# The first chunk's convolution kept on chip: products with diagonal matrices on PE and tap by tap sums on DVE, in place of a trip through DRAM

### Which function is being tuned?

```python
h = layernorm(x) @ W_fc1.T + b_fc1            # 4096 x 512
u, z = split(h @ W_in.T)                      # 4096 x 1024 each
u = sum(u_pad[:, k:k+L, :] * conv_w[:, k] for k in range(4)) + conv_b
u = silu(u)
dbc = u @ W_xproj.T                           # 64 wide
dt, B_ssm, C_ssm = split(dbc)
delta = softplus(dt @ W_dt.T + b_dt)
# for each channel d, state s:  h = exp(delta*A)*h + delta*u*B ;  y = sum_s h*C
y = (y + u * D) * silu(z)
out = x + (y @ W_out.T) @ W_fc2.T + b_fc2
```

### What was edited?

In chunk 0 only. The projected tiles stay in SBUF (`upre0`, now with 3 zero columns ahead of each tile); only the last 3 columns of each tile are stored to the scratch, for chunk 1. Channel tiles 0 to 3 are convolved on PE, as 4 products each with a 128x128 diagonal matrix of one tap's weights; ACT makes these 16 matrices in the setup stage, two in each turn of its loop. Tiles 4 to 7 are convolved on DVE in 4 passes each. All 8 weight folds move ahead of the layer norm's transposes (4 were among the convolutions). The small projection has a bank of its own (`bank_d`) and takes up each tile as its silu is done; the skip term of tiles 0 to 3 stands among the convolutions; two of chunk 0's first four softplus, and all four `delta_du` of POOL, move into the first steps of the scan.

```diff
+A_FIRST = [("fold", i) for i in range(CT)] + [("xln", 0), ("xln", 1),
+    ("in", 0), ("in", 4), ("conv", 0), ("in", 1), ("in", 5), ("conv", 1), ("in", 2), ("in", 6), ("skip0", 0), ("conv", 2),
+    ("in", 3), ("in", 7), ("skip0", 1), ("conv", 3), ("skip0", 2), ("skip0", 3),
+    ("dt", 0), ("dt", 1), ("c", 0), ("dt", 2), ("dt", 3)]
+SILU_FIRST = [0, 1, 4, 2, 5, 3, 6, 7]
...
+        diag = yT[:, 1].rearrange("p b c -> p (b c)")
...
-            sp.wait_ge(g0_closed, 2)
-            for i in range(CT):
-                sp.wait_ge(pre0_stored[i], 16)
-                for w in range(TAPS):
-                    sp.dma_start(taps0[i][w * CG:(w + 1) * CG, :, :],
-                                 pre_dram[i * P:(i + 1) * P, w:w + T].rearrange("(c j) t -> j c t", c=TAPS)).then_inc(taps0_landed[i], 16)
-                if i == 0:
-                    load_own(1)
+            sp.wait_ge(a_full, first_use("xln", FT - 1))
+            load_own(1)
...
# POOL, in the steps of the scan
+                            if first and x < G:
+                                delta_du(0, x)
...
-            for i in range(G):
-                delta_du(0, i)
...
# ACT
+                for e in range(2):
+                    nc.scalar.activation(diag[:, bass.ds((jp * 2 + e) * P, P)], ident[:], ACT.Copy,
+                                         scale=convw_c[:].rearrange("p i w -> p (i w)")[:, bass.ds(jp * 2 + e, 1)]).then_inc(diag_ready, 1)
...
+            def in_first(i):
+                src = take()
+                nc.scalar.activation(upre0[:, i, TAPS - 1:PRE], src[:], ACT.Identity, bias=bin_c[:, i:i + 1]).then_inc(a_free, 1)
+                if i == SILU_FIRST[-1]:
+                    wait_taken()
+                    act.dma_start(pre_dram[:, T:T + TAPS - 1].rearrange("(i p) w -> p i w", p=P), upre0[:, :, T:PRE]).then_inc(pre0_stored, 16)
...
+            def conv_first(i, use):
+                act.wait_ge(conv0_ready, i - G + 1)
+                act.wait_ge(silu_done, use - 1)
+                nc.scalar.activation(th[:], u[:, i, :], ACT.Tanh, bias=convb[:, i:i + 1], scale=0.5).then_inc(act_self, 1)
+                v = me.next()
+                nc.scalar.activation(u[:, i, :], u[:, i, :], ACT.Identity, bias=convb[:, i:i + 1], scale=0.5)
+                act.wait_ge(act_self, v)
+                nc.scalar.activation(th[:], th[:], ACT.Copy, bias=1.0).then_inc(tanh_ready, 1)
...
# PE
+            def conv_first(i):
+                wait_a(first_use("in", i))
+                dst = fill_a()
+                for w in range(TAPS):
+                    mm = nc.tensor.matmul(dst[:], diag[:, (i * TAPS + w) * P:(i * TAPS + w + 1) * P], upre0[:, i, w:w + T],
+                                          start=(w == 0), stop=(w == TAPS - 1))
+                mm.then_inc(a_full, 1)
+
+            def dbc_first(i):
+                pe.wait_ge(silu_done, SILU_FIRST.index(i) + 1)
+                mm = nc.tensor.matmul(bank_d[0][0:E, :], wx[:, i, :], u[:, i, :], start=(i == SILU_FIRST[0]), stop=(i == SILU_FIRST[-1]))
...
# PE's order for chunk 0
+            in_first(0)
+            in_first(4)
+            conv_first(0)
+            in_first(1)
+            in_first(5)
+            conv_first(1)
+            own_product(1, 0, bank_g01[1][0]).then_inc(g0_full, 1)
+            dbc_first(0)
+            in_first(2)
+            in_first(6)
+            skip_turn(0, 0, 0)
+            conv_first(2)
+            own_product(1, 1, bank_g01[1][1]).then_inc(g0_full, 1)
+            dbc_first(1)
+            dbc_first(4)
+            in_first(3)
+            in_first(7)
+            skip_turn(0, 0, 1)
+            conv_first(3)
+            dbc_first(2)
+            skip_turn(0, 0, 2)
+            dbc_first(5)
+            dbc_first(3)
+            dbc_first(6)
+            skip_turn(0, 0, 3)
+            dbc_first(7)
+            pe.wait_ge(dbc0_taken, 1)
+            dt_product(0)
...
# DVE
+            def conv_first(i):
+                dve.wait_ge(a_free, first_use("in", i) + A_BANKS)
+                for w in range(TAPS):
+                    src, scale = upre0[:, i, w:w + T], convw_c[:, i, w:w + 1]
+                    if w == 0:
+                        op = nc.vector.tensor_scalar(u[:, i, :], src, scale, None, ALU.mult)
+                    else:
+                        op = nc.vector.scalar_tensor_tensor(u[:, i, :], src, scale, u[:, i, :], ALU.mult, ALU.add)
...
```

More of the change, by code:

```diff
@@ L158, with first_use @@
 A_PER = len(A_USES)
+def first_use(name, i):
+    return A_SETUP + A_FIRST.index((name, i)) + 1
 def a_use(k, name, i, last=False):
@@ L203, in build @@
         convw = sb("convw", CT, TAPS)
+        convw_c = sb("convw_c", CT, TAPS)
         convb = sb("convb", CT)
@@ L245, in build @@
         wfc2T = big[:, 13312:14336].rearrange("p (m o) -> p m o", m=KT)
-        gnn_w = yT[:, 0, 0, :].rearrange("p (f o) -> p f o", f=FT)
-        bfc1 = yT[:, 0, 1, 0:KT]
+        gnn_w = xo[:, 0, 0:FT, :]
+        bfc1 = xo[:, 0, FT, 0:KT]
         rows = big2[:, :].rearrange("p (b n) -> p b n", b=2)
@@ L250, in build @@
         adj01 = [adj0, taps]
[L252 to L256, removed]
+        PRE = TAPS - 1 + T
+        upre0 = big2[:, 0:CT * PRE].rearrange("p (i t) -> p i t", t=PRE)
+        diag = yT[:, 1].rearrange("p b c -> p (b c)")
         fold = ud[:, 0:CG]
@@ L305, in build @@
         pre_stored = sem("pre_stored")
-        pre0_stored = [sem(f"pre0_stored{i}") for i in range(CT)]
-        taps0_landed = [sem(f"taps0_landed{i}") for i in range(CT)]
+        pre0_stored = sem("pre0_stored")
+        pad_zero = sem("pad_zero")
+        diag_ready = sem("diag_ready")
+        conv0_ready = sem("conv0_ready")
+        dbc0_full = sem("dbc0_full")
+        dbc0_taken = sem("dbc0_taken")
         taps_landed = sem("taps_landed")
@@ L330, in build @@
             (gnn_w, t["gnn_w"].rearrange("(f p) o -> p f o", p=P)),
-            (convw[:], t["conv_w"]), (convb[:], t["conv_b"]), (bdt[:], t["b_dt"]), (dpar[:], t["D"]),
+            (convw[:], t["conv_w"]), (convw_c[:], t["conv_wc"]), (convb[:], t["conv_b"]), (bdt[:], t["b_dt"]), (dpar[:], t["D"]),
             (amat[:], t["A_log"]),
@@ L342, in build @@
         ]
-        CONST_ALL = 16 * (len(CONSTS) + len(PADDED) + 1)
+        CONST_ALL = 16 * (len(CONSTS) + len(PADDED))
         @block.sync
@@ L352, in _ @@
                 sp.dma_start(dst, src).then_inc(const_landed, 16)
-            sp.dma_start(pre_dram[:, 0:TAPS - 1].rearrange("(i p) w -> p i w", p=P),
-                         state[:, 0:CT, 0:TAPS - 1]).then_inc(const_landed, 16)
             with sp.Fori(0, NJ // SETUP_SLOTS) as jp:
@@ L444, in _ @@
                 load_b(0, step)
+            sp.wait_ge(pre0_stored, 16)
             chunk(0, first=True)
@@ L506, in drive_of, with chunk @@
                                         ALU.mult).then_inc(drive_ready, 1)
-            def chunk(k, last=False):
+            def chunk(k, first=False, last=False):
                 for g in range(NG):
@@ L524, in chunk @@
                                 start_out(k + 1)
+            pool.wait_ge(rows_free, NJ + 2)
+            nc.gpsimd.memset(upre0[:, :, 0:TAPS - 1], 0.0).then_inc(pad_zero, 1)
             rstd_of(0)
             start_out(0)
-            for i in range(CT):
-                silu(u[:, i, :], i + 1)
-            for i in range(G):
-                delta_du(0, i)
-            chunk(0)
+            for n, i in enumerate(SILU_FIRST):
+                silu(u[:, i, :], n + 1)
+            chunk(0, first=True)
             with pool.Fori(1, NCH - 1) as k:
@@ L561, in _ @@
             a.per = SETUP_SLOTS * 3
+            act.wait_ge(pool_const, 6)
             with act.Fori(0, NJ // SETUP_SLOTS) as jp:
                 a.enter(jp)
+                for e in range(2):
+                    nc.scalar.activation(diag[:, bass.ds((jp * 2 + e) * P, P)], ident[:], ACT.Copy,
+                                         scale=convw_c[:].rearrange("p i w -> p (i w)")[:, bass.ds(jp * 2 + e, 1)]).then_inc(diag_ready, 1)
                 for b in range(SETUP_SLOTS):
@@ L582, in _ @@
                 act.wait_ge(xw_stored[b], 16 * (NJ // SETUP_SLOTS + 1))
-            act.wait_ge(dve_const, 4 + 4 * CT)
             me = Tally(4 * CT)
@@ L593, in xln_out, with skip_first, in_out @@
                                      ACT.Copy).then_inc(a_free, 1)
-            def in_out(k, i, first=False, first_store=False):
+            def in_first(i):
                 src = take()
-                pre = upre0[:, i, :] if first else upre[:]
-                if not (first or first_store):
+                nc.scalar.activation(upre0[:, i, TAPS - 1:PRE], src[:], ACT.Identity, bias=bin_c[:, i:i + 1]).then_inc(a_free, 1)
[10 more added lines that the diff above has]
+                nc.scalar.activation(th[:], th[:], ACT.Copy, bias=1.0).then_inc(tanh_ready, 1)
+            def skip_first(q):
+                act.wait_ge(silu_done, SILU_FIRST.index(q) + 1)
+                skip_term(0, q)
```

(110 more changed lines are left out.)

### What did one profiled run look like?

One profiled execution on the slowest core, in us unless ns is written; L12 is line 12 of the kernel. 1 busy time (PEld: TensorE's weight loads), 2 busy tenths in 40 slices (PEclk: granted clock), 3 DMA queues, 4 the chain that ended last, 5 costly groups with the idle time before them and its releaser, 6 DMA issues.

```text
span 2448.7 us, 39774 instructions
## 1 busy us (share of the span) xinstructions
PE 1944.9 (79%) x9256; PEld 1294.8 (53%) x9256; DVE 2199.4 (90%) x2532; ACT 1295.2 (53%) x2284; POOL 1675.4 (68%) x1394
## 2 busy tenths in 40 slices
PE   6998766988798869896989789886989676766666
PEld 5776524564565545553655455644555343434444
DVE  5688308999999989998999899999999999999997
ACT  0111146656565647555665656565656575556442
POOL 1111128878787869777887878786877797788763
PEclk9999988999899979997999889998999798878667
DMA  8999574771467235742666147714673045211110
GB/s 311 395 412 415 184 179 129 190 206 44 140 178 214 77 113 157 198 140 63 168 192 175 61 137 205 200 44 129 179 212 91 31 105 127 53 31 43 35 35 13
DMA packets 235426, 368.04 MB, mean 150 GB/s; under 512 B 27520, under 2 KB 147968, under 8 KB 230560
## 3 DMA queue, kind: packets, MB, share of 16 engines
q1 hardware_dynamic: 221088, 344.00, 47.4%
q10 hardware_dynamic: 14080, 21.24, 2.5%
HBM read 339.70 MB, written 25.44 MB: 149 GB/s over the span
## 4 chain that ended last, share of the span: by engine, by line
POOL 35%; issue 33%; DVE 6%; PE 2%; POOLq 1%; ACT 1%; DVEq 0%; ACTq 0%
POOL big L505 29%; POOL big L495 3%; DVE yT L1185 3%; POOL big L488 2%; DVE big L1175 2%; PE bank_t L956 1%; POOLq L504 1%; POOL xo L482 1%; PE bank_d L973 1%; ACT decay L672 0%; PE bank_a L927 0%; POOL big L490 0%; PE bank_g L875 0%; DVE big L1194 0%; POOL rstd L475 0%
## 5 line engine op out<-in xcount | busy, mean ns | idle before, releaser
L505 POOL TENSOR_TENSOR big<-big,bcast 128x512 f32<-128x512 f32 x1024 | 1299.7, 1279 | 424.3 <-DVE big L1175 417.9
L1175 DVE TENSOR_TENSOR_SCAN big<-decay,state,big 128x512 f32<-128x512 f32 x1024 | 1304.5, 1274 | 84.9 <-ACT decay L672 61.4
L672 ACT ACTIVATE decay<-big,amat 128x512 f32<-128x512 f32 x1024 | 704.1, 690 | 809.6 <-DVE big L1175 801.6
L956 PE MATMUL bank_t<-ident,big 128*128 128x128 f32 x4096 | 746.6, 312 | 413.0 <-DVE yT L1185 397.5
L956 PEld LDWEIGHTS bank_t<-ident,big 128*128 128x128 f32 x4096 | 512.6, 156 | 882.8 <-DVE yT L1185 712.6
L1185 DVE SCALAR_TENSOR_TENSOR yT<-bank_t,ccol,yT 128x512 f32<-128x512 f32 x1024 | 743.3, 726 | 1.7 <-PE bank_t L956 1.3
L875 PE MATMUL bank_g<-big,adj_r 128*128 128x256 f32 x1536 | 389.3, 388 | 0.0
L875 PEld LDWEIGHTS bank_g<-big,adj_r 128*128 128x128 f32 x1536 | 280.1, 195 | 52.9 <-issue 26.2
L902 PE MATMUL bank_a<-xlnT,win_c 128*128 (+1 forms) x512 | 291.4, 658 | 2.7 <-ACT big L612 1.7
L495 POOL TENSOR_TENSOR big<-big,th 128x512 f32<-128x512 f32 x128 | 163.1, 1274 | 52.5 <-ACT th L614 52.5
L467 POOL TENSOR_TENSOR ud<-ud,mhalf 128x1 f32<-128x1 f32 x32 | 17.6, 551 | 224.0 <-DVE ud L1112 224.0
(11 more groups left out here) (105 smaller groups left out, 1580.2 us busy)
## 6 DMA issues: line engine op xcount, KB each, us to landing
big<-in_adj SPq DMA_DIRECT2D x32, 2048.0 KB, 9.1
bcast<-b_scratch SPq DMA_DIRECT2D x256, 256.0 KB, 3.7
taps<-pre_scratch SPq DMA_DIRECT2D x228, 256.0 KB, 5.2
adj_r<-in_adjT SPq DMA_DIRECT2D x384, 128.0 KB, 3.0
big<-xw_scratch SPq DMA_DIRECT2D x384, 128.0 KB, 3.6
pre_scratch<-upre ACTq DMA_DIRECT2D x56, 256.0 KB, 5.2
adj_r<-in_adjT SPq DMA_DIRECT2D x32, 256.0 KB, 8.3
taps<-in_adjT SPq DMA_DIRECT2D x32, 256.0 KB, 9.1
```

The source lines that it names most:

```text
L505: nc.gpsimd.tensor_tensor(drive[:, unit % DRV_SLOTS, :], du[:, g * G + q, :], bcast[:, s % B_SLOTS, :], ALU.mult).then_inc(drive_ready, 1)
L672: nc.scalar.activation(decay[unit % DEC_SLOTS][:], delta[:, g * G + q, :], ACT.Exp, scale=amat[:, g * G + q, s:s + 1]).then_inc(decay_read ...
L956: mm = nc.tensor.transpose(bank_t[b % T_BANKS][:, q * P:(q + 1) * P], hbuf[:, s % 2, q, b * P:(b + 1) * P], ident[:])
L1175: nc.vector.tensor_tensor_scan(hbuf[:, s % 2, q, :], decay[unit % DEC_SLOTS][:], drive[:, unit % DRV_SLOTS, :], state[:, s, g * G + q:g * ...
```

### How fast was the old version?

| | before |
|---|---|
| median of 3 runs | 2450.97 us (2450.26 to 2450.98) |
| the profiled execution | 2450.53 us, span 2448.7 us |
| busy share of the span: PE, DVE, ACT, POOL | 79%, 90%, 53%, 68% |
| mean granted TensorE clock, of full speed | 0.889 |
| setup, span 10 to 285 us | DVE busy 191.5 us, DMA share 0.92 |
| stretch of chunk 0, 285 to 376 us | PE busy 61.2, DVE 5.9, ACT 40.9, POOL 25.7 us, DMA share 0.67 |
| scans, 376 to 2420 us | DVE busy 1990.6 of 2044 us |

### What was predicted before the run?

DVE, 97% busy outside chunk 0's stretch, bounds the kernel; the stretch is a chain. Its first scan comes 33 us earlier, the first state step only some 26, giving 2426 us, range 2418 to 2437.

### Did it help?

Run time went down by 1.3%.

The changed kernel takes 2419.3 us in the median of 5 runs (2417.96 to 2423.6), beside 2450.98 us for the kernel before (5 runs, 2450.26 to 2456.5). The ratio is 0.9873, 95% interval 0.9861 to 0.9886; of 2451 us that is 31 us, with 28 to 34 by the interval. The span of the profiled execution falls from 2448.7 to 2417.5 us.

What follows compares the result with a forecast made beforehand.

Steps and rivals of the forecast that it cites:

- the mechanism: Between chunk 0's layer norm and first scan: no DMA stands in the chain afterwards, first scan 33 us earlier.
- What ends the stretch comes off the end: From 287.48 to 375.65 us DVE is nearly idle, elsewhere 97% busy; time saved there shortens the kernel nearly in full.
- PE's sum: Chunk 0 before the first scan: projections 13.8, convolutions 13.8, small projections about 7, transposes and own products 4.5; 39 us.
- the last silu: Chunk 0: the last three silu follow one another behind the fourth convolution, some 8 us.
- the weight folds: Before chunk 0's layer norm transposes: the folds fit into PE's idle 7.7 us.
- The part given back: First state step: POOL's four `delta_du`, 2.5 us each, stand between the first four drives; complete only some 26 us earlier.
- The strongest rival: PE at half clock through chunk 0's stretch: 39 us become about 77, 2461 us; slower by over 0.2% had chance 0.04.

### Why was the prediction right?

The prediction was 2426 us, 2418 to 2437, and faster with chance 0.93; measured were 2419.3 us, 31 us below before. In chunk 0's stretch the mechanism was the one forecast; 6 of the 31 us came from a second cause that the prediction did not have.

**The main cause.** The convolution of chunk 0 no longer waits for a trip through DRAM, on a stretch in which DVE, the busiest engine, has almost nothing else to do. With the convolution on chip alone, and the old order behind it, the kernel took 2423.1 us (ratio 0.9891); with the new order alone, and the old convolution, 2440.6 us (ratio 0.9963). The first of these two also has the 18 more DVE instructions, worth 6.4 us by themselves (below). In the stretch, which is free of that, the convolution alone makes the fifth scan 22.2 us earlier and the order alone 10.2, both together 25.6 us; counted from the first projection of the stretch it is 21.9, 11.7 and 23.8 us.

**What ends the stretch comes off the end.** Right: the 25.6 us won by the fifth scan are still 25.2 us when chunk 1 starts. DVE is 97% busy from there on and has next to no slack in which to lose them.

**PE's sum.** Predicted were 39 us of work on PE at full clock, 3.44 us for a diagonal convolution, about 8 us for the last silu, the small projection done at 334 and the first scan at 342 us. Measured: PE busy 40.3 of the 45 us from 285 to 330, 3.6 to 3.7 us for a convolution, 9.7 us from the last PE convolution to the last silu, 333.05 and 342.56 us. That the last two fit so closely is in part luck. From its first projection to the first scan the stretch took 56.9 us, where the prediction's times give 54.5; but that projection started 1.8 us earlier than before. About half of the 1.8 us is the end of the setup, which came earlier in this execution. The other half is the clock: the weight folds, moved into PE's idle time, now run right before the transposes of the layer norm, and these eight products took 1.09 us at a granted clock of 1.00 of full speed, instead of 1.97 us at 0.50, the lower level, before, where PE had idled for 7.7 us. The prediction had the folds as free, and not as a gain.

**The part given back.** Predicted were 33 us at the first scan and 26 once the first state step, four scans, is done; measured 33.1 and 26.6 (31.3 and 24.8 counted from the first projection). The prediction laid the difference to POOL's four `delta_du`, the products that now stand between the first four drives, the inputs of the scans that POOL makes. They are indeed there; but a kernel with all of them ahead of the first scan took 2420.6 us, the same within noise: its first scan came 8.6 us later and its fifth, counted from the first projection, after 73.4 instead of 73.2 us. So the first scan's 33 us were never all to be had; POOL's queue up to the fourth drive sets the pace either way.

**The strongest rival** that the prediction named, half clock throughout the stretch and 2461 us, did not come: the granted clock was 0.98 from 285 to 330 us, where PE worked almost without a break, and fell to 0.61 only from 330 to 360 us, where it mostly waited.

**What failed: the sum ended with this stretch.** The prediction took the later chunks as unchanged. They became 6.4 us shorter, which took the time from the 2425 us that the stretch alone would give to near the low end of the range; that the range still held it is luck. Before, DVE idled 3.8 to 5.1 us each time its loop of chunks turned in chunks 1 to 4 (18.1 us in 4 waits for which no engine is shown); after the change 1.9 to 2.0 us are left. The change puts 18 more DVE instructions ahead of that loop. With 18 tiny instructions (and the small buffer that they write) added there to the kernel before, the long waits went too, the four turns shrank from 25.8 to 13.9 us together and the kernel took 2443.6 us (ratio 0.9976, interval 0.9966 to 0.9987), 6.4 us less. Of the 12 us won at the turns part is lost again within the chunks (chunks 1 to 5 are 7.6 us shorter in sum). In the changed kernel the turns win 10.4 us and chunks 1 to 5 are 6.6 us shorter.

The lost time lies between the first two register instructions of the loop's body, where DVE waits for no other engine beyond the first 0.3 us: 12.05 us over the four turns before, 0.41 us with the code moved, 0.41 us in the changed kernel. That it is a load of DVE's own code is argued. For it speaks the queue that loads instructions: within each of the four gaps before, and of the four in the kernel with the old convolution and the new order, one packet of 8,192 bytes starts, 1.8 to 2.1 us before DVE's next instruction (at the turn shown at 885.86 us, DVE going on at 887.62); and from the last scan of a chunk to the first of the next 4 such packets start before, 3 with the code moved. Whose code a packet held, the trace does not say.

### What carries over to other kernels?

Where the busiest engine stands idle for a stretch, price that stretch as a chain of its own: a trip through DRAM in it can be worth replacing by more work on engines that wait there anyway. Measure the gain not at the first instruction of the next stage but some steps in, where the stage has its full pace: here 33 us at the first scan were 25.6 at the fifth, and starting that stage 8.6 us earlier or later made no difference clear of noise, as POOL had the same work before the fourth scan. And when a loop takes less time though nothing in it changed, look at the idle time where the loop turns, and move its code by a few instructions as a test.

### What did the hardware show that was not expected?

A loop's turn can cost an engine several microseconds, and how many depends on where its code lies: 5.7 to 7.0 us from scan to scan over DVE's turn before, 3.3 to 3.6 us with the code moved by 18 instructions, where a scan and its sum take 1.83 us within the chunk. There are two gaps in it. From the loop's branch to the first instruction of its body 2.8 to 3.7 us pass in all six kernels, in part hidden behind the last scan and sum, which DVE still works on. From there to the second instruction it is 2.4 to 3.4 us where the code lies as before, and 0.1 us where it is moved. The Trainium skill, "Runtime: NRT & Kernel Launch", section "Instruction fetch mechanics", says that a taken branch to code outside the window that an engine holds makes it wait for a fetch. The gaps at the turns are in line with it, while which code DVE held is shown by no run here. The Trainium skill gives there 16 KiB as the size of a refill; the packets at these turns were mostly of 8,192 bytes.

The setup stage ended at different times in profiled executions that share its code: the first projection started at 285.69, 287.22 and 287.62 us in the changed kernel and the two made from it. Stretches are better compared from their own start than from that of the span.
